# Projecting queries and keys one step ahead of their copies into the stacks, in a software-pipelined attention kernel

## What was changed

Stage A of batch n runs in step n-1 instead of step n, while the copies of batch n into the stacks stay in step n, keys now ahead of queries. The pieces of stage A and the value projection get other parts of the step, and the three shared banks get another order of uses. The query remainders (low_q) are computed in part 1 of the next step. In the prologue, the stacks are filled in eight pieces each, the second pair before the second batch's normalization and the third pair during step 1. Statistics and normalization of the input move a step ahead as well. ScalarE's copies move with the pieces that they belong to. The diff, cut:

```diff
 STAGES = "ABCDE"
+LAG = {"A": -1, "B": 1, "C": 2, "D": 3, "E": 4}
...
-        lag = STAGES.index(stage)
+        lag = LAG[stage]
...
         USES = [
             [("o_a", "D", o_normed, 2, 1), ("o_b", "D", o_normed, 2, 2), ("o_nt", "D", ot_lo_done, 1, 1), ("y", "D", x2_done, 1, 1)],
-            [("c_t", "A", ct_lo_done, 1, 1), ("k", "A", k_lo_done, 2, 2), ("v", "B", v_done, 1, 1)],
-            [("max1", "C", max_t_copied, 2, 2), ("x_t", "A", x_t_copied, 1, 1), ("q", "A", q_lo_done, 2, 2),
-             ("max0", "B", max_t_copied, 2, 1), ("x2_t", "E", state_ready, 2, 2)],
+            [("max1", "C", max_t_copied, 2, 2), ("v", "B", v_done, 1, 1), ("c_t", "A", ct_lo_done, 1, 1),
+             ("k", "A", k_lo_done, 2, 2), ("x2_t", "E", state_ready, 2, 2)],
+            [("x_t", "A", x_t_copied, 1, 1), ("max0", "B", max_t_copied, 2, 1), ("q", "A", q_lo_done, 2, 2)],
         ]
...
                 at = Step(st.base + (i - back) // len(order)).batch(stage)
+                if at is not None and at.base == 1 and name in "qk":
+                    pe.wait_ge(full_done["qk".index(name)], C)
+                    break
                 if at is not None:
...
             def step(st):
-                a, b, c = st.batch("A"), st.batch("B"), st.batch("C")
-                a = a if st.base >= 2 else None
+                b, c = st.batch("B"), st.batch("C")
+                n = At(st.base) if 2 <= st.base < B else None
...
-                if a:
-                    if a.base + 2 < B:
-                        load(At(a.base + 2))
-                    stack_queries(a, range(C))
-                    stack_keys(a, range(C))
+                if n:
+                    if n.base + 2 < B:
+                        load(At(n.base + 2))
+                    stack_keys(n, range(C))
+                    stack_queries(n, range(C))
...
-            def fill_second():
-                nc.gpsimd.memset(q_st[1][:, :, :].bitcast(FP32), 0.0).then_inc(q_zeroed[1], 1)
-                nc.gpsimd.memset(k_st[1][:, :, :].bitcast(FP32), 1.0).then_inc(k_ones[1], 1)
+            def fill_stacks(u):
+
+                for tile, value, done in ((q_st[u], 0.0, q_zeroed[u]), (k_st[u], 1.0, k_ones[u])):
+                    for h in range(HC):
+                        nc.gpsimd.memset(tile[:, h, :].bitcast(FP32), value).then_inc(done, 1)
+
+            def fill_values():
                 nc.gpsimd.memset(v_sl[:, :, :, :, DK:SLOT].rearrange("p u t h e -> p (u t h) e"), 0.0).then_inc(v_zeroed, 1)
...
-            def fill_third():
-                nc.gpsimd.memset(q_st[2][:, :, :].bitcast(FP32), 0.0).then_inc(q_zeroed[2], 1)
-                nc.gpsimd.memset(k_st[2][:, :, :].bitcast(FP32), 1.0).then_inc(k_ones[2], 1)
+            def fill_others():
...
@@ -550,25 +556,30 @@
                     pool.wait_ge(st_ready, 16 * (B - 1))
                     unfold(0)
                 if st.base == 1:
+                    input_scale(At(2))
+                    normalize_input(At(2))
                     low_second(0, o_n, q_hi, q_lo, q_lo_done)
                     low_second(1, x_b, k_hi, k_lo, k_lo_done)
-                if st.base + 1 < B:
-                    n = At(st.base + 1)
+                    fill_stacks(2)
+                if st.base + 2 < B:
+                    n = At(st.base + 2)
                     input_scale(n)
                     normalize_input(n)
                 if d:
                     output_scale(d)
                     normalize_output(d)
                 if st.base == 1:
-                    fill_third()
+                    fill_others()
                     load_gates()
                 if st.base == 2:
                     load_ffn()
 
             input_scale(At(0))
+            pool.wait_ge(xn_done, 1)
+            fill_stacks(1)
             input_scale(At(1))
             normalize_input(At(1))
-            fill_second()
+            fill_values()
...
@@ -730,7 +741,7 @@
                 pe.wait_ge(max_parts_done, at.count(2, half + 1))
                 psum = free_bank(pe, st, use)
                 if use == "max0" and at.base == B - 1:
-                    pe.wait_ge(v_done, B - 1)
+                    pe.wait_ge(v_done, B)
                     psum = max_bank(at, use)
                 nc.tensor.transpose(psum[0:2 * HC * TC, 0:P],
                                     max_parts[:, half, :, :, :, :].bitcast(FP32).rearrange("p a c h t -> p (a c h t)"),
@@ -754,7 +765,8 @@
                     pe.wait_ge(x_parts_done, 2 * (p + 1))
                 if n == 0:
                     pe.wait_ge(w1_split, 8)
-                    pe.wait_ge(max_t_copied, 2 * (B - 2) + 2)
+                    pe.wait_ge(q_lo_done, 2 * B)
+                    pe.wait_ge(max_t_copied, 2 * (B - 2) + 1)
                 elif n < TP:
...
             def layer3(n):
                 pe.wait_ge(g2_done, n + 1)
+                if n == 0:
+                    pe.wait_ge(state_ready, 2 * (B - 1))
                 if n >= 1:
                     pe.wait_ge(g3_done, n)
                 for half in range(2):
@@ -809,8 +823,6 @@
             def layer4(n):
 
                 pe.wait_ge(g3_done, n + 1)
-                if n == 0:
-                    pe.wait_ge(state_ready, 2 * (B - 1))
                 if n >= 1:
...
@@ -863,12 +873,11 @@
             def transpose_state(st, e):
                 pe.wait_ge(x2n_done, e.count(1, 1))
                 if e.base == B - 4:
-                    pe.wait_ge(uv_done, TP)
+                    pe.wait_ge(max_t_copied, 2 * (B - 1) + 1)
                 transposes(free_bank(pe, st, "x2_t"), x2n, x2_tp_ready)
 
...
@@ -885,37 +892,45 @@
                         if c:
                             transpose_max(st, c, 1, "max1")
                     if j == 1:
-                        if st.base == 1:
-                            project_q(st, At(1))
-                        if a:
-                            transpose_x(st, a)
+                        if b and st.base > 1:
+                            project_v(st, b, 0)
+                            project_v(st, b, 1)
                         if d:
                             transpose_outputs(st, d, 1)
                         if st.base == LAST:
                             transpose_state(st, e)
-                    if j == 2 and a:
-                        project_q(st, a)
+                    if j == 2 and a and st.base > 1:
+                        transpose_context(st, a)
                     if j == 3:
-                        if st.base == 1:
-                            project_k(st, At(1))
                         if d:
                             transpose_normed(st, d)
-                        if a:
+                        if a and st.base > 1:
+                            transpose_x(st, a)
+                    if j == 4:
+                        if b and st.base > 1:
+                            transpose_max(st, b, 0, "max0")
+                        if a and st.base > 1:
                             project_k(st, a)
-                    if j == 4:
-                        if b:
-                            transpose_max(st, b, 0, "max0")
                     if j == 5 and d:
                         project_y(st, d)
                     if j == 6 and e and st.base < LAST:
                         transpose_state(st, e)
-                    if j == 5 and st.base == 1:
-                        project_v(st, b, 0)
-                    if j == 6 and st.base == 1:
-                        project_v(st, b, 1)
-                    if j == 7 and b and st.base > 1:
-                        project_v(st, b, 0)
-                        project_v(st, b, 1)
+                    if j == 7 and a:
+                        project_q(st, a)
+                    if st.base == 1:
+                        if j == 1:
+                            project_q(Step(0), At(1))
+                        if j == 2:
+                            project_k(Step(0), At(1))
+                        if j == 3:
+                            project_v(st, b, 0)
+                            project_v(st, b, 1)
+                            transpose_x(st, a)
+                        if j == 4:
+                            transpose_context(st, a)
+                            transpose_max(st, b, 0, "max0")
+                        if j == 6:
+                            project_k(st, a)
                     if st.base == B and 2 <= j < 2 + TP:
                         products(0, j - 2)
                     if st.base == LAST and 1 <= j < 1 + TP:
...
@@ -929,17 +944,17 @@
                 nc.tensor.transpose(misc[1][:, 0:P], ident[:, :], ident[:, :])
             transpose_weight(0, weight_bank[0])
             transpose_weight(1, weight_bank[1])
-            transpose_context(Step(0), At(0))
-            transpose_x(Step(0), At(0))
+            transpose_context(Step(-1), At(0))
+            transpose_x(Step(-1), At(0))
             pe.wait_ge(wq_copied, 1)
             pe.wait_ge(w_t_copied, 1)
```

(95 more changed lines are left out.)

## The computation

```python
def block(x, ctx):                       # 8 x 256 x 256 each
    q, k, v = proj(layernorm(x), Wq, bq), proj(ctx, Wk, bk), proj(ctx, Wv, bv)   # 16 heads of 16 columns
    p = softmax(q @ k.T / 4)             # per batch and head, 256 x 256
    x = x + tanh(g_xattn) * ((p @ v) @ Wo.T + bo)
    return x + tanh(g_ffn) * ffn(layernorm(x))

def ffn(x):
    gf = sigmoid(gelu-net(mean of x over rows))         # one number per batch
    for _ in range(3):
        tf = sigmoid(gelu(gelu(gelu(x @ w1 + b1) @ w2 + b2) @ w3 + b3) @ w4 + b4)
        x = x + (0.1 + adaptive_range * (0.7 * gf + 0.3 * tf - 0.5) * 2) * twist(x)
    return x                             # twist permutes the four 64-column quarters, two of them negated
```

## Baseline

| What | before |
|---|---|
| Time, median of 3 runs | 267.17 us (266.41 to 269.35) |
| Time of the profiled execution | 267.34 us, span 265.5 us |
| TensorE, VectorE, ScalarE, GpSimd busy | 241.5, 195.3, 168.7, 125.2 us |
| Stretch 16.00 to 35.40 us (step 1, start of step 2): TensorE, VectorE busy, granted clock | 14.37, 18.14 us, 0.84 |
| Stretch 35.40 to 51.15 us (rest of step 2): the same | 14.93, 11.28 us, 0.98 |
| Stretch 91.00 to 111.00 us (step 5): the same | 19.64, 18.10 us, 1.00 |
| Stretch 131.40 to 151.00 us (step 7): the same | 19.60, 16.11 us, 1.00 |
| Share of the chain that ended last: TensorE, VectorE, ScalarE | 77%, 11%, 4% |

### Profiler output for the unedited kernel

One profiled execution on the slowest core, in us unless ns is written; L12 is line 12 of the kernel. 1 busy time (PEld: TensorE's weight loads), 2 busy tenths in 40 slices (PEclk: granted clock), 3 DMA queues, 4 the chain that ended last, 5 costly groups with the idle time before them and its releaser, 6 DMA issues.

```text
span 265.5 us, 5723 instructions
## 1 busy us (share of the span) xinstructions
PE 241.5 (91%) x1970; PEld 171.1 (64%) x1970; DVE 195.3 (74%) x478; ACT 168.7 (64%) x362; POOL 125.2 (47%) x166
## 2 busy tenths in 40 slices
PE   7787598999899999999899989999999898999970
PEld 6665365777678777677678657756675666565640
DVE  5589969689889889889869886641411429998885
ACT  2453458567667767767667767587676555656765
POOL 5497959213344253353330240095093599992002
PEclk9999779999999999999999999999999999999996
DMA  5853534524224224205204200000000000000045
GB/s 159 284 192 127 195 102 159 175 85 159 83 86 163 80 84 155 88 7 175 67 7 159 84 2 5 0 6 0 2 0 0 0 2 1 1 0 4 0 139 178
DMA packets 24727, 21.37 MB, mean 80 GB/s; under 512 B 3851, under 2 KB 24667, under 8 KB 24699
## 3 DMA queue, kind: packets, MB, share of 16 engines
q1 hardware_dynamic: 23162, 19.95, 22.5%
q10 hardware_dynamic: 1008, 0.92, 1.0%
q0 software_dynamic: 528, 0.14, 0.4%
HBM read 5.97 MB, written 2.10 MB: 30 GB/s over the span
## 4 chain that ended last, share of the span: by engine, by line
PE 77%; DVE 11%; ACT 4%; issue 3%; DMA 1%; ACTq 1%; POOL 1%; DVEq 1%; POOLq 0%
PE bank L617 18%; PE bank L719 11%; PE bank L652 10%; PE bank L767 9%; PE bank L796 8%; PE bank L611 6%; DVE neg_max L1326 5%; PE bank L660 5%; PE bank L787 4%; PE bank L805 3%; PE bank L745 2%; DMA x<-in_L_xattn_Wq_dram 1%; DVE max_parts L1337 1%; DVE x L1510 1%; PE bank L817 1%
## 5 line engine op out<-in xcount | busy, mean ns | idle before, releaser
L1326 DVE TENSOR_REDUCE neg_max<-bank 128x2 f32<-128x512 f32 x128 | 81.8, 683 | 13.5 <-PE bank L652 13.2
L1132 ACT ACTIVATE probs<-bank 128x512 f32<-128x512 f32 x128 | 69.8, 599 | 22.0 <-PE bank L660 21.5
L652 PE MATMUL bank<-k_st,q_st 63*128 63x256 f32 x256 | 47.6, 315 | 4.8 <-DVE neg_max L1326 2.4
L660 PE MATMUL bank<-q_st,k_st 64*128 64x256 f32 x256 | 47.5, 316 | 0.0
L652 PEld LDWEIGHTS bank<-k_st,q_st 63*128 63x128 f32 x256 | 34.1, 189 | 18.4 <-issue 10.7
L490 POOL TENSOR_TENSOR var_eps<-mean_var_all,eps 128x2 f32<-128x2 f32 x8 | 1.6, 202 | 82.6 <-DVE mean_var_all L1367 82.6
L660 PEld LDWEIGHTS bank<-q_st,k_st 64*128 64x128 f32 x256 | 33.6, 189 | 2.3 <-issue 2.0
L719 PE MATMUL bank<-probs,v_sl 128*32 128x256 f32 x512 | 34.6, 388 | 0.0
L796 PE MATMUL bank<-v_sl,w_sb 128*128 128x512 f32 x48 | 23.6, 614 | 0.5 <-ACT v_sl L1038 0.5
L536 POOL TENSOR_SCALAR xr<-x,mean_var_all,rstd_all 128x256 f32<-128x256 f32 x16 | 22.3, 1401 | 0.0
L719 PEld LDWEIGHTS bank<-probs,v_sl 128*32 128x32 f32 x512 | 13.4, 110 | 10.4 <-ACT probs L1132 0.6
(11 more groups left out here) (205 smaller groups left out, 522.8 us busy)
## 6 DMA issues: line engine op xcount, KB each, us to landing
q_st<-q_hi SPq DMA_DIRECT2D x32, 128.0 KB, 2.1
k_st<-k_hi SPq DMA_DIRECT2D x30, 128.0 KB, 2.1
x_in<-in_x_dram SPq DMA_DIRECT2D x8, 256.0 KB, 2.7
c_in<-in_ctx_dram SPq DMA_DIRECT2D x8, 256.0 KB, 3.2
q_st<-q_lo SPq DMA_DIRECT2D x16, 128.0 KB, 2.1
k_st<-k_lo SPq DMA_DIRECT2D x16, 128.0 KB, 2.1
out_dram<-x SPq DMA_DIRECT2D x4, 256.0 KB, 2.2
out_dram<-x SPq DMA_DIRECT2D x7, 128.0 KB, 1.8
```

What stands on the lines that cost most here:

```text
L652: return nc.tensor.matmul(psum[:, t * S:(t + 1) * S], q_st[b.ring][rows, j, t * P:(t + 1) * P], k_st[b.ring][rows, j, :], start=True, stop ...
L660: return nc.tensor.matmul(st_bank[e][:, i * S:(i + 1) * S], k_st[c.ring][rows, 2 * g + i, t * P:(t + 1) * P], q_st[c.ring][rows, 2 * g + i ...
L1132: nc.scalar.activation(probs[:, j % 4, 2 * e_row:2 * e_row + 2, :].rearrange("p i s -> p (i s)"), st_bank[e_row][:, :], ACT.Exp, scale=DK ...
L1326: nc.vector.tensor_reduce(neg_max[:, j // 4, i, j % 4, :], max_psum(b, j, i)[:, :].rearrange("p (t s) -> p t s", t=TC), AX.X, ALU.max, neg ...
```

## Timing with the edit

New time over old: 1.036, so slower.

The changed kernel takes 275.73 us (median of 5 runs, 275.16 to 276.57) against 266.41 us for the kernel before on the same chip (median of 5). The ratio is 1.036, with a 95% interval of 1.0321 to 1.0399: slower by 9.3 us, where 259.2 us had been forecast.

A forecast was written before the change was run, and what follows sets the result against it. TensorE was taken to set the pace mid-kernel, and VectorE step 1. The terms 1.9 - 3.8 - 4.5 - 2.1 = -8.5 us, with 0.5 us held back, led to 259.2 us, range 255.0 to 264.5 us.

The forecast's parts named there:

- VectorE limits that step already, and three small operations of batches 1 to 3 add about 1.9 us to it: Step 1: VectorE sets its length, and three small added operations lengthen it by about 1.9 us.
- the 4.5 us of TensorE work that step 1 took in: Step 1: one batch's queries, keys and two groups of transposes move in, 4.5 us; only VectorE's 1.9 us was counted.
- Step 7 has no such work left and should shorten by about 3.8 us.: Step 7: without front-end work it shortens by about 3.8 us, VectorE holding back part of the 4.5 us.
- With fills cut into eighths and written earlier, both should go, about 2.5 us and 2 us: Start of step 2: VectorE's 2.80 us copy and TensorE's half clock afterwards go, saving about 2.5 and 2 us.
- Three waits at step starts, 2.1 us: From 55 to 155 us: three TensorE waits, read as late stack copies, end with copies a step ahead, saving 2.1 us.
- The strongest way to the other side: Six full steps: new bank order makes ScalarE's or VectorE's copies wait, 2 us each, giving 271 us; called unlikely, no own chance.
- the sum: Whole kernel: 1.9 - 3.8 - 4.5 - 2.1 = -8.5 us, before 0.5 us is held back.
- the 0.5 us held back: Whole kernel: 0.5 us of the gain withheld for uneven VectorE work, as statistics and normalization meet in a step's third eighth.

## Review

### Why the prediction was wrong

**The main cause.** The kernel became 9.3 us slower (266.41 to 275.73 us) mainly because the change moved the statistics of the input a step ahead on VectorE but left the loads where they were. In step 1 VectorE stands 5.32 us waiting for batch 3's x, which is issued at 31.31 us behind step 1's other transfers; the last row maxima of step 1 stand behind it in order, and step 2 starts at 36.83 us instead of 28.22. Of these 8.6 us, 3.9 go when the loads are issued earlier (step 2 then starts at 32.93 us). This was shown from both sides. The kernel before with that one move of the statistics took 270.68 us, 1.64% more (0.92 to 2.36%). With the x of batches 3 and 4 issued earlier, and the last batch's values late in both, the changed kernel fell by 5.9 us, from 273.50 to 267.61. The changed kernel with those statistics alone moved back, and its loads left, was not measured. The Trainium skill ("PSUM — Partial Sum Buffer", section "Engine vs sequencer instructions") says that VectorE's queue is strictly first in, first out; the trace agrees: the last scores of step 1 were finished at 31.3 us, and their maxima began at 35.42, behind the statistics.

**The second cause.** The value projection went from part 7 to part 1 of a step. In full steps no loss shows (steps 3 to 6 got 0.8 us shorter). In step 8 the last batch's projection (1.6 us) had filled the time in which VectorE and GpSimd normalize the batch that TensorE transposes next. Without it TensorE waited 1.06 us for ScalarE and 1.78 us for GpSimd (0.25 before) and fell to half clock, and steps 8 and 9 took 46.23 us instead of 43.23. Part of the 1.78 us is GpSimd's own: in all four profiled executions without the projection there, its normalization took 3.46 us, with a subtraction of VectorE starting 1.23 us into it, against 2.43 us in all six with it. With that one projection put back in a bank of its own, and that step's transposes of the normalized state moved to the third bank, the changed kernel took 273.50 us (2.33% over the kernel before instead of 3.6%). With the loads early as well it took 267.61 us, 0.36% over (0.05 to 0.67%): together the two account for nearly all of the 3.6%.

**Step by step.**

- *"VectorE limits that step already, and three small operations of batches 1 to 3 add about 1.9 us to it"* (step 1). This is the step that failed, in two ways. The operations were priced by their duration, 1 us for the statistics, and not by when their input arrives; and the 4.5 us of TensorE work that step 1 took in were put at nothing, as overlapped with VectorE's. Step 1 lengthened by 8.6 us. With the waits for loads gone it was still 4.7 us longer, about the work that it took in: with loads early and values late, TensorE was busy 25.10 us up to step 2 (32.93 us) against 20.66 before (28.22 us), and idle 7.83 against 7.56. The idle time did not shrink, where the prediction had the work go into it. Three times TensorE waited for ScalarE or VectorE in that step (1.32, 0.34 and 1.29 us with the loads early).
- *"Step 7 has no such work left and should shorten by about 3.8 us."* Right in kind; it shortened by 2.5 us (19.59 to 17.08), with TensorE busy 15.84 of the 17.08 us.
- *"With fills cut into eighths and written earlier, both should go, about 2.5 us and 2 us"* (a 2.80 us copy of VectorE behind GpSimd's fills, and half clock after it). Wrong as a mechanism: eighths in the kernel before gave 266.58 us, ratio 0.9986 (0.994 to 1.0033), and the copy still ended with the last piece. With the change's earlier place of the fills, and loads early and values late, the copy took 0.39 us, and step 2 takes 20.54 us at full clock against 22.86, so 2.3 us and not 4.5; no run moved the fills alone. In the changed kernel itself step 2 gained 0.8, and there part of step 2 still ran at half clock (0.81 from 34 to 43 us).
- *Three waits at step starts, 2.1 us, which "copies a step ahead" would end.* They went. Steps 3 to 6 shortened by 0.8 us, as small waits on VectorE's maxima took part of the gain.
- *The strongest way to the other side* had been a wait between two uses of a bank in each full step. No such wait is seen there: the full steps got faster. One wait of that kind, 1.32 us on ScalarE's copy of the keys, stands in step 1. The loss came from the two ends of the pipeline, and steps 8 and 9, which lost 3.0 us, have no term in the prediction.

Taken together, the sum forecast 8.0 us less, and the profiled span grew by 7.9. Of the 15.9 us between them, step 1 makes 6.7, step 2 with its fills 3.7, steps 8 and 9 3.0, and step 7 and steps 3 to 6 1.3 each; the tail (0.4 longer) and the 0.5 us held back nearly cancel.

Without the two losses the change would still give nothing. With both put right the kernel took 267.61 us, 0.36% more than before, and the profiled span is 265.4 us against 265.5: step 1 takes 4.7 us more, and step 2, steps 3 to 6 and step 7 give back 2.3, 0.8 and 2.5, with 0.8 lost behind. Moving one batch's front end from the last step that has one to the first moves the work rather than removing it; here TensorE's idle time in the first step did not take it up.

The runs do not settle one thing: whether step 1 could be shortened through its waits. Shortening two of them (1.32 to 0.73 us, 1.29 to 0.48) brought step 2 forward by 0.8 us, but half clock followed, and the time (ratio 1.01, 1.0059 to 1.014) can't be told from that without it (1.0139, 1.0079 to 1.0199).

### What to carry to other kernels

When a stage is moved ahead in a software pipeline, move the loads that feed it by as much, and look up when each transfer is issued in its queue before you price the operation by its duration: here VectorE's wait of 5.32 us held up the row maxima behind it, and TensorE with them. Then walk through the first and the last steps one by one, since work that is only filler in a full step can be what covers a dependency in the last one. Work moved into a step is free only if it goes into idle time of its engine.

### What the hardware showed that was not expected

- A VectorE copy of 16 columns between on-chip tiles did not get in between GpSimd's fills, long or short. Beside two fills of 1.8 us each it took 2.80 us and ended at 30.91 us, with the last fill (30.88). Started among sixteen fills of 0.31 us each, it took 1.34 us and ended at 31.51, with the last of them too (31.48). Away from fills the same copy takes 0.17 us. The Trainium skill ("SBUF — State Buffer", section "Who interferes with whom") says that, when VectorE runs in one of its two-port modes, whichever of the two engines issues first gets the port pair that they share for the whole instruction, and the other blocks. The ends agree with that; which mode the copy ran in no run shows. Eight of the short fills took 2.08 us together, less than eight times 0.31, so they overlap in the trace, and the series held the copy up like one fill.
- Half a microsecond in the start of a VectorE instruction decided whether GpSimd lost one. A subtraction of two tiles (two instructions of 128x512, 1.29 us together) that began 1.74 us after the start of GpSimd's normalization left that at 2.43 us; when it began 1.23 us after, as the second half of the normalization was due, that half took 2.25 us instead of 1.22.
- The same waits of TensorE need not bring the same clock. In step 1 of the changed kernel it waited 1.32, 0.34 and 1.29 us, and the granted clock was 0.72 from 28 to 34 us; with two loads early it waited 1.32, 0.34 and 1.29 us again, and the clock was 1.00. The edit need not be the reason: with the loads unmoved and only the last batch's values put back, far behind step 1, the waits were 1.31, 0.34 and 1.29 us, and the clock in the same stretch was 1.00.
